# Attention's input normalised by features on GpSimd and VectorE, in place of transposes on TensorE

**Trace summary.** One profiled execution on the slowest core, in us unless ns is written; L12 is line 12 of the kernel. 1 busy time (PEld: TensorE's weight loads), 2 busy tenths in 40 slices (PEclk: granted clock), 3 DMA queues, 4 the chain that ended last, 5 costly groups with the idle time before them and its releaser, 6 DMA issues. The chain is left out here.

```text
span 3516.4 us, 87586 instructions
## 1 busy us (share of the span) xinstructions
PE 3425.4 (97%) x28948; PEld 2924.2 (83%) x28948; DVE 2773.5 (79%) x6123; ACT 2617.6 (74%) x4556; POOL 1693.9 (48%) x1450
## 2 busy tenths in 40 slices
PE   5999999999999999999999999986999999999999
PEld 4888888888888888888888888865888888888888
DVE  6788888888888888888888888856777777777776
ACT  3778788888888887888888887875767666676765
POOL 1566666666666666666666665662121211212122
PEclk9999999999999999999999999988999999999999
DMA  4444444454544444444545444431121211111120
GB/s 134 128 122 140 124 134 135 122 147 115 146 123 140 125 136 129 128 141 118 150 116 145 121 142 124 128 103 63 61 72 48 72 51 69 66 53 72 48 72 37
DMA packets 412463, 377.95 MB, mean 107 GB/s; under 512 B 31857, under 2 KB 326897, under 8 KB 412402
## 3 DMA queue, kind: packets, MB, share of 16 engines
q1 hardware_dynamic: 412402, 377.16, 36.1%
HBM read 242.30 MB, written 134.22 MB: 107 GB/s over the span
## 5 line engine op out<-in xcount | busy, mean ns | idle before, releaser
L434 POOL TENSOR_TENSOR probs_lo<-probs,probs_hi 128x512 f16<-128x512 f32 x1024 | 1218.3, 1193 | 820.4 <-ACT probs L495 820.2
L488 ACT ACTIVATE probs_hi<-bank,exp_scale 128x512 f16<-128x512 f32 x1024 | 704.0, 687 | 288.9 <-PE bank L913 279.6
L495 ACT ACTIVATE probs<-bank,exp_scale 128x512 f32<-128x512 f32 x1024 | 706.2, 690 | 0.7 <-POOL probs_lo L434 0.7
L811 DVE TENSOR_REDUCE row_max<-bank 128x2 f32<-128x512 f32 x1024 | 667.5, 683 | 11.7 <-PE bank L954 9.4
L1308 POOL TENSOR_TENSOR tanh_r<-tanh_r,y_sb 128x512 f32<-128x512 f32 x128 | 174.2, 1392 | 817.5 <-DVE tanh_r L1533 817.5
L954 PE MATMUL bank<-k_stack,q_stack 96*128 96x256 f16 x2048 | 397.0, 275 | 6.8 <-DVE row_max L811 5.9
L913 PE MATMUL bank<-q_stack,k_stack 97*128 97x256 f16 x2048 | 394.6, 274 | 1.5 <-ACT probs L495 1.5
L935 PE MATMUL bank<-v_sb,probs_hi 128*128 128x65 f16 x2048 | 321.6, 197 | 12.3 <-POOL probs_lo L434 4.9
L984 PE MATMUL bank<-ctx_hi,wk_hi 128*128 128x256 f32 x1024 | 312.8, 305 | 17.2 <-DVE ctx_lo L719 15.4
L984 PE MATMUL bank<-xn_hi,wq_hi 128*128 128x256 f32 x1024 | 310.6, 303 | 0.1
L938 PE MATMUL bank<-v_sb,probs_hi 128*128 128x65 f16 x2048 | 310.0, 191 | 0.0
(11 more groups left out here) (177 smaller groups left out, 10827.4 us busy)
## 6 DMA issues: line engine op xcount, KB each, us to landing
k_stack<-parts_dram SPq DMA_DIRECT2D x384, 128.0 KB, 2.9
q_stack<-parts_dram SPq DMA_DIRECT2D x384, 128.0 KB, 2.9
ctx_raw<-in_ctx_t SPq DMA_DIRECT2D x64, 512.0 KB, 4.6
x_sb<-in_x SPq DMA_DIRECT2D x128, 256.0 KB, 3.3
parts_dram<-parts_k SPq DMA_DIRECT2D x128, 256.0 KB, 3.0
parts_dram<-parts_q SPq DMA_DIRECT2D x128, 256.0 KB, 2.5
res<-in_x SPq DMA_DIRECT2D x128, 256.0 KB, 2.8
x_dram<-res SPq DMA_DIRECT2D x128, 256.0 KB, 3.0
```

The lines of the kernel that those rows point to most:

```text
L434: nc.gpsimd.tensor_tensor(probs_lo[u % HALVES][:, :, :], probs[u % 2][:, :, :], probs_hi[u % HALVES][:, :, :], ALU.subtract).then_inc(prob ...
L488: nc.scalar.activation(probs_hi[u % HALVES][:, :, :].rearrange("p a t -> p (a t)"), st_bank[u % 2][:, :], ACT.Exp, scale=exp_scale[:, n % ...
L495: nc.scalar.activation(probs[u % 2][:, :, :].rearrange("p a t -> p (a t)"), st_bank[u % 2][:, :], ACT.Exp, scale=exp_scale[:, n % 2:n % 2 ...
L811: nc.vector.tensor_reduce(row_max[:, u, :], s_bank[u % 2][:, :].rearrange("p (j t) -> p j t", j=T), AX.X, ALU.max).then_inc(max_ready, 1)
```

**Starting point.**

| | us |
|---|---|
| median of 3 runs (3517.92 to 3519.23) | 3518.22 |
| profiled execution, its own time | 3518.19 |
| profiled execution, span | 3516.4 |
| TensorE matmul busy | 3425.4 (97%) |
| VectorE busy | 2773.5 (79%) |
| ScalarE busy | 2617.6 (74%) |
| GpSimd busy | 1693.9 (48%) |

**Task.**

```python
x = x + tanh(g_xattn) * attention(layernorm(x), ctx, ctx, Wq, bq, Wk, bk, Wv, bv, Wo, bo)
x = x + tanh(g_ffn) * ffn(layernorm(x), W_r, W_k, W_v, mu_r, mu_k)

def layernorm(x):                      # over the 512 features of a token
    return (x - mean(x)) / sqrt(var(x) + 1e-05)

def attention(query, key, value, ...):
    Q, K, V = query @ Wq.T + bq, key @ Wk.T + bk, value @ Wv.T + bv
    attn = softmax(Q @ K.T / sqrt(32))     # for each of 16 heads
    return (attn @ V) @ Wo.T + bo
```

**Patch.** The input is also given in a second copy with features on partitions (`x_t`), and that copy is loaded as `xt`, two sequences deep. The statistics still come from the copy by tokens, but at slots 1 and 2. The scale and the shift of the 256 tokens are columns; SyncE writes these columns to memory, two transfers each, and reads them back as rows spread over all partitions. GpSimd multiplies `xt` by the row of scales in four pieces of 128x256 (slots 8, 9, 11 and 12), and VectorE adds the row of shifts in two pieces of 128x512 (slots 12 and 15). ScalarE and VectorE make the high and the low part from `xt`. The eight transposes of a sequence and the two normalising passes of ScalarE are left out. SyncE now waits inside a step for the columns to land, ahead of loading the residual input.

```diff
+        norm = sb("norm_a", [P, 2, T], F32)
+        rstd, centre = norm[:, 0, :], norm[:, 1, :]
...
+        xt = [sb(f"xt{i}", [P, C, S], F32) for i in range(2)]
+        norm_rows = sb("norm_rows", [P, 2, S], F32)
...
+        SCALE_SLOTS = (8, 9, 11, 12)
+        SHIFT_SLOTS = (12, 15)
...
+            def load_input(b, n):
+                if n >= 1:
+                    sp.wait_ge(ln_step, 2 * T * (b - 1) + T)
+                for j in range(T):
+                    sp.dma_start(x_sb[j][:, :], x[b, j * P:(j + 1) * P, :]).then_inc(x_in[j], DMA_INC)
+                if n >= 2:
+                    sp.wait_ge(xt_lo, 2 * (b - 1))
+                sp.dma_start(xt[n % 2][:, :, :], x_t[b, :, :].rearrange("(c p) t -> p c t", p=P))\
+                    .then_inc(xt_in[n % 2], DMA_INC)
+            def spread_norm(b, n):
+                if n == B - 1:
+                    sp.wait_ge(xt_lo, 2 * (B - 1))
+                sp.wait_ge(centre_ready, b + 1)
+                for i in range(2):
+                    for j in range(T):
+                        sp.dma_start(norm_dram[i, j * P:(j + 1) * P].rearrange("(p o) -> p o", o=1),
+                                     norm[:, i, j:j + 1]).then_inc(norm_saved, DMA_INC)
+                sp.wait_ge(norm_saved, 4 * DMA_INC * (b + 1))
+                for i in range(2):
+                    sp.dma_start(norm_rows[:, i, :], norm_dram[i:i + 1, :].to_broadcast([P, S]))\
+                        .then_inc(norm_in, DMA_INC)
...
-                if has(n + 1):
-                    for j in range(T):
-                        if n >= 0:
-                            sp.wait_ge(xt_psum, 2 * s + j + 1)
-                        sp.dma_start(x_sb[j][:, :], x[s + 1, j * P:(j + 1) * P, :]).then_inc(x_in[j], DMA_INC)
                 if n == -1:
+                    load_input(0, 0)
                     load_weights()
                     load_context(1, 1)
                 if has(n):
                     save(s, n, 0, 0, parts_k, k_lo_ready, k_saved)
                     save(s, n, 1, 0, parts_k, k_lo_ready, k_saved)
+                if has(n + 2):
+                    load_input(s + 2, n + 2)
+                if has(n + 1):
+                    spread_norm(s + 1, n + 1)
...
+            def scale_input(b, n, c):
+                if c == 0:
+                    pool.wait_ge(norm_in, 2 * DMA_INC * (b + 1))
+                    pool.wait_ge(xt_in[n % 2], loaded(b, n))
+                part = xt[n % 2][:, c, :]
+                nc.gpsimd.tensor_tensor(part, part, norm_rows[:, 0, :], ALU.mult).then_inc(xt_scaled, 1)
...
             def step(s, n):
                 if n == 0:
                     pool.wait_ge(w_lo_ready["k"], 1)
                     pool.wait_ge(w_lo_ready["q"], 1)
+                    pool.wait_ge(xt_scaled, C)
                     for i, stack in enumerate(k_stack):
...
-                    if k == 13 and has(n + 1):
+                    if k == 3 and has(n + 1):
                         if n == -1:
                             pool.wait_ge(consts, 2)
                         pool.wait_ge(ln_step, 2 * T * (s + 2))
                         nc.gpsimd.tensor_tensor(var_eps[:, :], mean_var[:, :, 1], eps[:, :], ALU.add).then_inc(var_ready, 1)
                         pool.wait_ge(var_ready, s + 2)
-                        nc.gpsimd.tensor_tensor(rstd[:, :], var_eps[:, :], minus_half[:, 0:T], ALU.pow)\
-                            .then_inc(rstd_ready, 1)
+                        if n >= 0:
+                            pool.wait_ge(norm_saved, 4 * DMA_INC * (s + 1))
+                        nc.gpsimd.tensor_tensor(rstd, var_eps[:, :], minus_half[:, 0:T], ALU.pow).then_inc(rstd_ready, 1)
                     if has(n - 2):
                         probs_rest(s - 2, n - 2, k)
+                    if k in SCALE_SLOTS and has(n + 1):
+                        scale_input(s + 1, n + 1, SCALE_SLOTS.index(k))
...
             def transposed_hi(b, n, j):
-                act.wait_ge(xt_psum, 2 * b + j + 1)
+                act.wait_ge(xt_ready, 2 * b + j + 1)
                 if n > 0:
                     act.wait_ge(q_psum, 2 * b)
-                nc.scalar.activation(xn_hi[:, :, j * P:(j + 1) * P], acc[1 - j][:, :].rearrange("p (c t) -> p c t", c=C),
-                                     ACT.Copy).then_inc(xt_hi, 1)
+                cs = slice(2 * j, 2 * j + 2)
+                nc.scalar.activation(xn_hi[:, cs, :], xt[n % 2][:, cs, :], ACT.Copy).then_inc(xt_hi, 1)
...
-            def normalised(b):
-                act.wait_ge(centre_ready, b + 1)
-                for j in range(T):
-                    nc.scalar.activation(x_sb[j][:, :], x_sb[j][:, :], ACT.Identity, bias=centre[:, j:j + 1],
-                                         scale=rstd[:, j:j + 1]).then_inc(xn_ready, 1)
...
-                    if k == 15 and has(n + 1):
-                        normalised(s + 1)
...
+            def shift_input(b, n, half):
+                dve.wait_ge(xt_scaled, C * b + 2 * half + 2)
+                part = xt[n % 2][:, 2 * half:2 * half + 2, :]
+                nc.vector.tensor_tensor(part, part, norm_rows[:, 1:2, :].to_broadcast([P, 2, S]), ALU.add)\
+                    .then_inc(xt_ready, 1)
+            def transposed_lo(b, n, j):
                 dve.wait_ge(xt_hi, 2 * b + j + 1)
-                at = slice(j * P, (j + 1) * P)
-                nc.vector.tensor_tensor(xn_lo[:, :, at], acc[1 - j][:, :].rearrange("p (c t) -> p c t", c=C),
-                                        xn_hi[:, :, at].bitcast(F32), ALU.subtract).then_inc(xt_lo, 1)
+                cs = slice(2 * j, 2 * j + 2)
+                nc.vector.tensor_tensor(xn_lo[:, cs, :], xt[n % 2][:, cs, :], xn_hi[:, cs, :].bitcast(F32),
+                                        ALU.subtract).then_inc(xt_lo, 1)
...
-            def layer_norm(b):
+            def layer_norm(b, n):
                 dve.wait_ge(rstd_ready, b + 1)
-                nc.vector.scalar_tensor_tensor(out=centre[:, :], in0=mean_var[:, :, 0], scalar=-1.0, in1=rstd[:, :],
+                if n >= 1:
+                    dve.wait_ge(norm_saved, 4 * DMA_INC * b)
+                nc.vector.scalar_tensor_tensor(out=centre, in0=mean_var[:, :, 0], scalar=-1.0, in1=rstd,
                                                op0=ALU.mult, op1=ALU.mult).then_inc(centre_ready, 1)
...
-                    if k == 12 and has(n + 1):
+                    if k == 1 and has(n + 1):
+                        statistics(s + 1, n + 1)
+                    if k == 2 and has(n + 1):
                         dve.wait_ge(ln_step, 2 * T * (s + 1) + T)
-                        if n >= 0:
-                            dve.wait_ge(xn_ready, 2 * (s + 1))
...
-                    if k == 11 and has(n + 1):
-                        statistics(s + 1, n + 1)
-                    if k == 12 and has(n + 1):
+                    if k == 2 and has(n + 1):
                         variance(s + 1)
-                    if k == 15 and has(n + 1):
-                        layer_norm(s + 1)
+                    if k == (7 if n == -1 else 4) and has(n + 1):
+                        layer_norm(s + 1, n + 1)
...
+                    if k in SHIFT_SLOTS and has(n + 1):
+                        shift_input(s + 1, n + 1, SHIFT_SLOTS.index(k))
...
-            def transpose_x(s, n, j):
-                if j == 0:
-                    if has(n - 4):
-                        pe.wait_ge(x1_ready, 2 * (s - 4) + 2)
-                    elif n >= 1:
-                        pe.wait_ge(q_lo_ready, 2 * s)
-                else:
-                    pe.wait_ge(k_lo_ready, 2 * s + 1)
-                pe.wait_ge(xn_ready, 2 * s + j + 1)
-                for c in range(C):
-                    last = nc.tensor.transpose(acc[1 - j][:, c * P:(c + 1) * P], x_sb[j][:, c * P:(c + 1) * P],
-                                               eye_sb[:, :])
-                last.then_inc(xt_psum, 1)
...
-                    else:
-                        pe.wait_ge(xt_lo, 2 * s + 1)
+                    elif has(n - 4):
+                        pe.wait_ge(x1_ready, 2 * (s - 4) + 2)
+                    elif n >= 1:
+                        pe.wait_ge(q_lo_ready, 2 * s)
...
                         if has(n):
-                            pe.wait_ge(xt_lo, 2 * s + 2)
+                            pe.wait_ge(k_lo_ready, 2 * s + 1)
...
-                    if k in (1, 3) and has(n):
-                        transpose_x(s, n, k // 2)
...
-        x=a["x"], ctx_t=_np.ascontiguousarray(a["ctx_1024"].transpose(0, 2, 1)), g_a=everywhere(a["g_xattn"]),
+        x=a["x"], x_t=_np.ascontiguousarray(a["x"].transpose(0, 2, 1)), ctx_t=_np.ascontiguousarray(a["ctx_1024"].transpose(0, 2, 1)), g_a=everywhere(a["g_xattn"]),
```

More of the change, by code:

```diff
@@ L32, with attention_pass @@
 I32 = mybir.dt.int32
-def attention_pass(nc, psum, early, eye_sb, minus_half, mix_weights, x, ctx_t, g, wq_t, bq, wk_t, bk, wv_t, bv,
-                   wo_t, bo, eye, parts_dram, x1):
```

(33 more changed lines are left out.)

**Effect.** Run time went up by 11.6%.

| | before, us | after, us |
|---|---|---|
| median of four runs | 3518.48 | 3925.56 (3921.66 to 3933.74) |
| ratio | 1 | 1.116, 95% interval 1.1146 to 1.1174 |
| profiled execution, its own time | 3518.19 | 3923.88 |
| span | 3516.4 | 3922.0 |
| TensorE matmul busy, share of the span | 97% | 89% |

The change made the kernel 407 us slower, 6.4 us for each of the 64 sequences. From its first to its last product with the weights `fk`, the feed-forward pass takes 1074.6 us in both traces; the loss lies in attention.

What follows compares the result with a forecast made beforehand. The prediction took TensorE to bound attention: 64 us for transposes plus 13 for earlier row maxima, minus 19 for GpSimd's new work and 3 for the start, gives 55 us faster, 3463 us, range 3420 to 3520.

Steps and rivals of the forecast that it cites:

- The way to the other side that the prediction named: Attention: GpSimd waits for the late row of scales, outlasts the probability buffers, stalls TensorE 1.5 us a sequence: 3550 us; slower 0.17.
- The step that TensorE bounds this stretch: Steady stretch of attention: TensorE is the bound, busy 1799 of 1800 us, while VectorE, ScalarE and GpSimd have time free.
- transposes left out are 64 us won: Attention: two groups of four transposes leave TensorE, 0.45 to 0.55 us each, 1.0 us a sequence, 64 us for 64 sequences.
- The step that VectorE's wait for ScalarE's copy goes: Attention: with the input ready, row maxima come sooner and perhaps 0.2 us more of TensorE's waits goes, 13 us.
- VectorE's added work: VectorE in attention: two adds near 0.69 us each, 1.4 us a sequence against 6 us free.
- the 0.69 us of the forecast: VectorE in attention: each of the two new adds was put near the 0.69 us of its existing add.
- 0.75 us: GpSimd in attention: four multiplies, half the bias add's size, about 0.75 us each, 3 us against 13 us free.
- GpSimd's backlog: Attention: GpSimd's new work shares the bias adds' slots, so TensorE waits for the small parts of the probabilities.
- the 19 us taken off: Attention: deduction for TensorE's waits behind GpSimd's new work, 0.3 us a sequence, 19 us.

**Why the prediction was wrong.**

The prediction was 3463 us, 55 us faster; measured were 3925.56 us, 407 us slower (ratio 1.116, 1.1146 to 1.1174), far outside its range of 3420 to 3520.

**The main cause is that the columns of scales and shifts land late.** The sum of the prediction had no term for the two trips through memory in each step. SyncE writes the columns as 512 pieces of 4 bytes, side by side in the same 2 KB, and stands in program order until the last has landed, 7.9 us a sequence; the rows that GpSimd multiplies by and the residual input that it adds to are both transferred behind that wait. With the same 512 pieces written 512 bytes apart the wait was 3.0 us and the kernel took 3615.15 us (one run), so 310 of the 407 us go with writing them side by side. With rows of 1 and 0 set once at the start, and no trips at all, it took 3597.23 us. In the kernel before no transfer stores a column of 128 partitions, so its trace had no price for such a trip; its loads of 128 KB landed in 2.9 us.

**The way to the other side that the prediction named came, but it was priced too low and was not the only one.** It was that GpSimd waits for a late row of scales and stalls TensorE 1.5 us a sequence, for 3550 us. Measured, GpSimd waited 6.7 us a sequence for the row, and TensorE 3.8 us for the low parts of the probabilities. With all transfers kept but rows set once used in place of those read back, so that GpSimd waited for no row, the kernel still took 3903.97 us (one run): then GpSimd waited 4.9 us a sequence for the residual input, which SyncE loads behind the same wait.

**The step that TensorE bounds this stretch, and that transposes left out are 64 us won, was wrong.** It was read from a busy time of 1799 of 1800 us and from 0.66 us against 0.22 us between two scores. With six of the eight transposes of a sequence left out of the kernel before, and nothing else changed, it took 3517.04 us (ratio 0.9997, 0.9987 to 1.0007). TensorE, freed earlier, only waited longer for VectorE's row maxima (its weight loads stood 47.5 us in place of 28.3 over 50 sequences). Read from the trace, ScalarE and then VectorE set the pace in these slots: ScalarE is busy 5.12 of 5.80 us where the transposes are made, and VectorE 7.96 of 8.50 us where its row maxima follow. A matmul's end is modelled in this profile, so a busy time of 1799 of 1800 us did not mean that TensorE had no time left. The Trainium skill, in Perfetto Trace Analysis, section Identifying the Most-Contended Engine, says that the matmul busy share is not a good measure of how close TensorE is to its roofline; the trace agrees: the share was 99.97% in the stretch of the kernel before, and six of eight transposes could go without moving the time.

**The step that VectorE's wait for ScalarE's copy goes, so that the row maxima come sooner (13 us), failed too.** The input did lie ready, 3.6 us before the copy started in the step looked at. But VectorE's wait for the copy fell only from 3.3 to 2.4 us a sequence, since the copy stands in ScalarE's order behind the exponentials of its slot, and ScalarE there waits for GpSimd.

**VectorE's added work was counted as two adds against 6 us free; the move of the statistics was not counted at all.** They went from slot 11, where VectorE has time, to slot 1, ahead of the row maxima that TensorE waits for. With rows of 1 and 0 set once, moving the statistics back to slot 11 took the kernel from 3597.23 to 3545.69 us, 51 us. As an estimate some 29 of the 51 us came by way of TensorE's granted clock: with the statistics in slot 1 it fell to about half, after TensorE's waits, in 15 of 49 steps, which were 1.47 us longer than the others; with the statistics in slot 11 it stayed at 1.00. The adds themselves took 1.12 us in the changed kernel in place of the 0.69 us of the forecast, and the multiplies 0.83 us in place of 0.75 us. With the statistics back in slot 11 the adds took 0.70 us, with GpSimd busy beside them as well, so what stretched them is open.

**GpSimd's backlog was named rightly, but that 28 us is near the 19 us taken off is in part luck.** With rows set once and the statistics back, 28 us remain against the kernel before. Counted between the starts of ScalarE's first exponentials, slot 0 is 1.60 us longer there, and the trace shows ScalarE waiting 1.3 us a sequence for GpSimd in it. Slot 15 is 1.35 us shorter, without ScalarE's two normalising passes, for which the forecast had taken nothing on either side. That the backlog is the cause of the 28 us was not tested by a run.

Together: 328 us for the trips (310 of them for pieces side by side, the rest for the trips as such), 51 us for the statistics, 28 us that remain: 407 us. The transposes add nothing, as far as the kernel before shows it; in the changed kernel their worth was not measured by itself.

**What to carry to other kernels.**

Before counting time on an engine as won, look at what the next waits behind that work are: if another engine works without a gap in those slots, the time freed turns into waiting, and leaving the work out of the old kernel is a cheap way to find out. The small transfers here were priced by where their pieces fell, not by their bytes: for a column turned into a row through memory, measure the time from issue to landing of a transfer of that very shape, and look at what stands in the queue behind the wait for it. When work moves to another slot, price it by what that slot waits for, not by the engine's average free time, and look whether TensorE's clock falls after the new wait.

**What the runs showed of the hardware.**

Four transfers of 128 pieces of 4 bytes, side by side in the same 2 KB of memory, took 7.9 us from the last issue to the last landing; the same pieces 512 bytes apart took 3.0 us, and four rows of 512 bytes, into the same 2 KB, 2.9 us. During the slow landing the 16 DMA engines show a busy share of 0.00 for 4 us at a stretch, so the busy rows do not show it, only the wait of the queue behind it does. The Trainium skill, in DMA: Bandwidth & Descriptors, section Specifications, says that a transfer under 512 bytes is done as a read, a change and a write back; the runs show that pieces of 4 bytes were not slow by their size alone (3.0 us apart), only side by side (7.9 us); whether such a write back is the cause no run here shows.

In the changed kernel TensorE was busy 0.45 of 3 us, and after that its granted clock was 0.51 for 3 us while it worked without a gap. In the kernel with rows set once and the statistics in slot 1 it was busy 2.11 of 3.50 us, and after that the clock was 0.53 for 3.5 us. In the kernel before, and with the statistics back in slot 11, the clock stayed at 1.00 from 400 to 2200 us.
